# Query projections in 32 bits for all heads, and the maxima of the scores as a tree that begins while the last score tile is in PSUM

## The chip, the cores and the metric

One Trainium2 chip, eight cores. Each core runs the same program on its own batch element, and no core talks to another. A core has TensorE (PE, matrix products into PSUM), VectorE (DVE), ScalarE (ACT), GpSimd (POOL) and SyncE (SP, which here only starts transfers). The metric is the device time in microseconds of the slowest core.

## What is computed

A block of three residual steps on x (8 x 64 x 512): cross-attention to a context of 1601 keys, a state-space mixer, and a mixture of eight low-rank experts. Only the first is touched:

```python
q = (layernorm(x) @ q_proj_w.T)   # 32 heads of 128
k = (ctx @ k_proj_w.T)            # 8 key heads of 128, each serves 4 query heads
v = (ctx @ v_proj_w.T)
q, k = rmsnorm(q, q_norm_w), rmsnorm(k, k_norm_w)
scores = q @ k.T / sqrt(128) + mask
x = x + (softmax(scores) @ v) @ o_proj_w.T
```

## The kernel before

`cross_attention` handles the 8 key heads one after another (loop `for s in range(U)`, once for each engine, L569 to L626 on TensorE). A head's four query heads and 64 tokens stand side by side as 256 columns (`QC`). Keys run along partitions in 13 tiles of 128 (`KT`), the last with 65 valid rows. Most products are made in half precision from a high and a low part of each operand, with three products for one (`split3`, L399 to L403).

The order of each engine's instructions is written out by hand, and semaphores tie the engines together. In the turn of head s, TensorE makes the scores of head s in seven pairs of tiles (`scores(s, p)`), and between them the keys of head s+1 (`keys(i)`), value tiles (`vals(i)`), the query of head s+1 (`query`), its transpose (`turn_query`), then the output product of head s-1 (`values(s - 1, h)`), the transposes for the maxima (`turn_maxima`, `spread_maxima`) and the squares of the next keys. VectorE takes each pair of score tiles out of PSUM into `S` (`evacuate`, L863), writes the low parts of keys and values (`fill`, L818 and L823), normalises the next query (`query_normed`, L843, which writes `qs`), reduces the scores over the 13 tiles (`maximum`, L872, writes `mx`), reduces the transposed maxima to one number for each column (`overall`, L887, writes `top`), and takes the spread maximum off the scores (`subtract`, L894). ScalarE makes the exponentials and high parts. GpSimd makes the reciprocal root of the key norms (`power`, L1025), the low part of the probabilities (`low`, L290), the low part of the squares of the keys (`low_squares`, L1020), and the sums of the exponentials (`total`, L298 to L310: adds of 1536, 768 and 256 elements in a partition).

Two places matter here. `turn_query(s + 1)` (L459) waits for `qs_ok`, and TensorE runs its queue strictly in order. And the queries differ: heads 0 and 1 (`WHOLE_QUERIES`) are projected in 32 bits from `xT` and `wq_st` (L452, 8 products); the other six in half precision (L446, 24 products) from `x_parts` and `wq_parts`. The parts of the weights are made in `wq_split`, by one cast on ScalarE (L695) and two differences of 1024 elements on VectorE (L831), before and after `overall`. The staging buffer holds one head's weights, so their transfer waits for the splits. Value tiles and keys share three PSUM banks (`pF`): a new fill waits until VectorE has written the low part of the third before it.

Of the kernel before, what the change touches and what calls it, by code (L numbers as in the profile page):

```python
# [4 lines left out]
F32 = mybir.dt.float32  # L5
# [174 lines left out]
WO_HOMES = 10  # L180
WHOLE_QUERIES = 2


def cross_attention(nc, keep, home, mixer, x, ctxT, maskT, wq, wkv, wo, norm_w):
    with ExitStack() as ctx:
# [26 lines left out]
        o_all = sb("o_all", [P, KV_HEADS, QC], F32)  # L212
        mx = sb("mx", [P, QC], F32)
        top = sb("top", [P, 2], F32)
        psum_p = sb("psum_p", [P, QC], F32)
# [32 lines left out]
        for slot in range(2):  # L248
            for part in (w_h, w_l):
# [3 lines left out]

        wq_stage = wq_st[:, 0, :, :]
        wq_parts = wq_st[:, 1, :, :].rearrange("p k c -> p (k c)").bitcast(F16).rearrange("p (a k c) -> p a k c", a=2, k=KC)
        x_parts = sb("x_parts", [P, 2, KC, TOK], F16)

        pF = [acc] + [pb(f"pF{i}", [P, 512]) for i in range(1, 3)]
# [6 lines left out]
         z_ok, rk_ok, s_ok, s_out, mx_ok, idt, mt_ok, top_ok, mb_ok, sub_ok, exp_ok, ph_ok, pl_ok, pl_pool, pl_last, sum_ok, pv_ok, part_ok, den_ok, o_ok,  # L265
         q_ok, qss_ok, qms_ok, qrs_ok, qs_ok, qt_ok, qhi_ok, qlo_ok, wo_made, v_hi, v_lo, x_hi, x_lo, wq_hi, wq_lo) = [sem(n) for n in (
             "folded consts nw_in nw_ok x_in mask_in ctx_hi ctx_lo w_hi w_lo proj fill_hi fill_lo sql_ok ss_ok zr_ok zt_ok "
             "z_ok rk_ok s_ok s_out mx_ok idt mt_ok top_ok mb_ok sub_ok exp_ok ph_ok pl_ok pl_pool pl_last sum_ok pv_ok part_ok den_ok o_ok "
             "q_ok qss_ok qms_ok qrs_ok qs_ok qt_ok qhi_ok qlo_ok wo_made v_hi v_lo x_hi x_lo wq_hi wq_lo").split()]
        ctx_in = [sem(f"ctx_in{n}") for n in range(len(CTX_JOBS))]  # L270
# [46 lines left out]
        def _(sp):  # L317
# [11 lines left out]
            def load_wq(s):  # L329
                if s == WHOLE_QUERIES:  # L330
                    sp.wait_ge(q_ok, 1)
                elif s > WHOLE_QUERIES:
                    sp.wait_ge(wq_lo, 2 * (s - WHOLE_QUERIES))
                slot = 1 if s == 1 else 0
                sp.dma_start(wq_st[:, slot, :, :], wq[s]).then_inc(wq_in[slot], 16)

# [30 lines left out]
            for g in range(2, 6):  # L367
                if g < 4:
                    sp.wait_ge(wq_lo, 2 * (U - WHOLE_QUERIES))
                else:  # L370
                    sp.wait_ge(q_ok, U)
                load_wo(g)
# [26 lines left out]
        def _(pe):  # L399
# [33 lines left out]
            def query(s):  # L433

                if s < WHOLE_QUERIES:
                    pe.wait_ge(wq_in[s], 16)
                else:
                    pe.wait_ge(x_lo, 1)
                    pe.wait_ge(wq_lo, 2 * (s - WHOLE_QUERIES + 1))
                wait(pe, qlo_ok, s)  # L440
                wait(pe, z_ok, s)
                if s >= WHOLE_QUERIES:
                    for k in range(KC):
                        for j, (u, v) in enumerate(((0, 0), (0, 1), (1, 0))):
                            for h in range(2):
                                mm = pe.matmul(pq[half_rows(h), :], x_parts[:, u, k, :], wq_parts[:, v, k, h * 2 * HD:(h + 1) * 2 * HD],  # L446
                                               start=k == 0 and j == 0, stop=k == KC - 1 and j == 2)
                    mm.then_inc(q_ok, 1)
                    return
                for k in range(KC):  # L450
                    for h in range(2):
                        mm = pe.matmul(pq[half_rows(h), :], xT[:, k, :], wq_st[:, s % 2, k, h * 2 * HD:(h + 1) * 2 * HD],  # L452
                                       start=k == 0, stop=k == KC - 1)
                mm.then_inc(q_ok, 1)
# [194 lines left out]
        def _(act):  # L649
# [41 lines left out]

            def wq_split(s):
                act.wait_ge(wq_in[0], 16 * s)
                act.wait_ge(q_ok, s)
                act.activation(wq_parts[:, 0, :, :], wq_stage, ACT.Copy, scale=S_W).then_inc(wq_hi, 1)  # L695

            def query_squares(s):
# [47 lines left out]
            gather_squares(0)  # L745
            act.activation(x_parts[:, 0, :, :], xT[:, :, :], ACT.Copy, scale=S_CTX).then_inc(x_hi, 1)

            for s in range(U):
                ahead = s + 1 < U

                def keys(i):
                    if ahead:
                        fill(("K", s + 1, i))

                def vals(i):
                    if i < len(value_jobs(s)):
                        fill(("V",) + value_jobs(s)[i])

                if s:
                    for job in value_jobs(s - 1)[2:]:  # L760
                        fill(("V",) + job)
                    high(s - 1, 0)
                if ahead:
                    query_squares(s + 1)
                if s + 2 < U:
                    wq_split(s + 2)
# [24 lines left out]
        def _(dve):  # L791
# [35 lines left out]

            def wq_split(s, half):
                dve.wait_ge(wq_hi, s - WHOLE_QUERIES + 1)
                rows = slice(half * KC // 2, (half + 1) * KC // 2)  # L830
                dve.scalar_tensor_tensor(out=wq_parts[:, 1, rows, :], in0=wq_stage[:, rows, :], scalar=S_W, in1=wq_parts[:, 0, rows, :],  # L831
                                         op0=ALU.mult, op1=ALU.subtract).then_inc(wq_lo, 1)

            def query_mean(s):
                wait(dve, qss_ok, s + 1)
                wait(dve, qrs_ok, s)
                scale = 1.0 if s < WHOLE_QUERIES else S_CTX * S_W
                dve.tensor_scalar(q_ms[:, :], q_ss[:, :], 1.0 / (HD * S_Q * S_Q), EPS * scale ** 2 / (S_Q * S_Q), ALU.mult, ALU.add).then_inc(qms_ok, 1)

# [16 lines left out]
            def evacuate(s, p):  # L856
# [11 lines left out]
                ins.then_inc(s_out, 1)  # L868

            def maximum(s):  # L870
                wait(dve, s_out, 7 * (s + 1))
                dve.tensor_reduce(mx[:, :], S[:, s % 2, :, :].rearrange("p t q -> p q t"), AX.X, ALU.max).then_inc(mx_ok, 1)  # L872

            def first_maxima(s):

                dve.wait_ge(mt_ok, s)
                dve.wait_ge(s_out, 7 * s + 6)
                dve.tensor_reduce(mx[:, :], S[:, s % 2, 0:KT - 1, :].rearrange("p t q -> p q t"), AX.X, ALU.max).then_inc(folded, 1)

            def last_maxima(s):  # L880
                dve.wait_ge(folded, 1)
                dve.wait_ge(s_out, 7 * U)
                dve.tensor_tensor(mx[:, :], mx[:, :], S[:, s % 2, KT - 1, :], ALU.max).then_inc(mx_ok, 1)

# [23 lines left out]
            for j in range(4):  # L908
# [36 lines left out]
            norms(0)  # L945
            dve.wait_ge(x_hi, 1)
            dve.scalar_tensor_tensor(out=x_parts[:, 1, :, :], in0=xT[:, :, :], scalar=S_CTX, in1=x_parts[:, 0, :, :],
                                     op0=ALU.mult, op1=ALU.subtract).then_inc(x_lo, 1)
            dve.wait_ge(mask_in, 32)

            for s in range(U):
# [19 lines left out]
                evacuate(s, 3)  # L971
                if s == 0:
                    wq_split(s + 2, 0)
                if s > 1:
                    output(s - 2)
                evacuate(s, 4)
                keys(0)
                evacuate(s, 5)
                keys(1)
                if not ahead:  # L980
                    first_maxima(s)
                evacuate(s, 6)
                if not s:
                    keys(2)
                if ahead:
                    query_normed(s + 1)
                    maximum(s)
                else:
                    last_maxima(s)
# [5 lines left out]
                if s + 2 < U:  # L995
                    wq_split(s + 2, 1 if s == 0 else 0)
# [4 lines left out]
                if 0 < s < U - 2:  # L1001
                    wq_split(s + 2, 1)
                subtract(s, 0)
# [780 lines left out]
```

## Time and profile before

| | us |
|---|---|
| median of three timed runs | 398.94 (398.47 to 399.53) |
| span of the profiled execution, slowest core | 389.7 |
| median less that span (launch and end) | 9.2 |
| TensorE busy in the span | 362.6 (93%) |
| VectorE busy | 301.0 (77%) |
| ScalarE busy | 182.1 (47%) |
| GpSimd busy | 212.2 (54%) |
| attention stage | about 0 to 279 |
| mixer and experts | about 279 to 387 |

The profile gives no time of its own for the profiled execution beyond its span, so the median stands in the table. The span runs from a core's first instruction to its last. A row of the timeline gives the start, the duration (which counts a wait for a memory port in), the engine, the line and the tiles. A bracket says how long the engine had been idle and what ended that.

### The profile page before, as it was taken

To read this page: it belongs to the slowest core of one execution; us is meant where nothing else is said; L and a number is where in the kernel's file an instruction comes from. 1 tells how busy PE (TensorE), PEld (TensorE's weight loads), DVE (VectorE), ACT (ScalarE), POOL (GpSimd) and SP (SyncE) were. 2 spreads that over 40 slices of the span, in tenths; PEclk is the share of its full clock that TensorE was granted. 3 is DMA by queue.
4 is the path that set the end of the run, shared out by engine and by line. 5 is a ranking of instruction groups with operands and counts; after the bars stand their busy time and mean duration, and the time that the engine had idled before them with its cause. 6 is when DMAs were issued, how large, how long until landed. Compare 5 with 4: busy or idle time off the path is not lost. (4 is left out here: it accounts for less than half of the span.)

```text
span 389.7 us, 7565 instructions; the slowest of 8 cores (377.1 to 389.7 us)
## 1 busy us (share of the span) xinstructions
PE 362.6 (93%) x2951; PEld 248.6 (64%) x2951; DVE 301.0 (77%) x560; ACT 182.1 (47%) x332; POOL 212.2 (54%) x201
## 2 busy tenths in 40 slices
PE   5989988989989989989998999999996999999996
PEld 4555676678677678677687688465753344444574
DVE  3772898797999798899799796985557677777852
ACT  3663834917915825934833734324055633333210
POOL 0115415599797797798698696601105444444520
PEclk9899999999999999999999999999998788888888
DMA  7968007003007003004103700999999999960000
GB/s 177 295 184 278 2 2 217 0 2 109 0 3 217 0 3 109 1 2 155 62 2 108 209 8 11 294 318 341 336 336 338 333 341 338 330 233 1 2 0 15
DMA packets 12672, 55.62 MB, mean 143 GB/s; under 512 B 2782, under 2 KB 6302, under 8 KB 9566
## 3 DMA queue, kind: packets, MB, share of 16 engines
q1 hardware_dynamic: 12638, 55.15, 44.2%
q8 instruction: 24, 0.39, 0.4%
q14 instruction: 10, 0.08, 0.1%
HBM read 55.01 MB, written 0.13 MB: 142 GB/s over the span
## 5 line engine op out<-in xcount | busy, mean ns | idle before, releaser
L290 POOL TENSOR_TENSOR p_l<-S,p_h 128x1792 f16<-128x1792 f32 (+2 forms) x15 | 48.6, 3241 | 30.5 <-ACT p_h L725 30.5
L863 DVE SCALAR_TENSOR_TENSOR S<-pS,rk,mask 128x256 f32<-128x256 f32 x104 | 44.7, 475 | 21.2 <-PE pS L402 17.0
L402 PE MATMUL pF<-w_h,context 128*128 128x256 f16 (+1 forms) x288 | 50.4, 273 | 3.7 <-DVE values L823 3.7
L1020 POOL TENSOR_TENSOR keys<-keys 128x400 f16<-128x400 f32 (+1 forms) x32 | 31.3, 980 | 27.9 <-ACT keys L681 27.9
L872 DVE TENSOR_REDUCE mx<-S 128x256 f32<-128x3328 f32 x7 | 41.8, 5975 | 0.0
L402 PE MATMUL pS<-qh,keys 128*128 128x256 f16 x208 | 40.7, 273 | 1.1 <-DVE S L863 1.0
L402 PE MATMUL pF<-context,w_h 128*128 128x400 f16 (+1 forms) x160 | 40.2, 333 | 0.9 <-DVE xT L119 0.9
L402 PE MATMUL pF<-w_l,context 128*128 128x256 f16 (+1 forms) x144 | 39.3, 273 | 0.0
L719 ACT ACTIVATE S<-S,lnb 128x1792 f32<-128x1792 f32 (+3 forms) x18 | 27.5, 1532 | 23.8 <-DVE S L894 23.8
L402 PE MATMUL pO<-p_h,values 128*128 128x256 f16 x208 | 36.9, 273 | 0.0
L402 PEld LDWEIGHTS pF<-w_h,context 128*128 128x128 f16 (+1 forms) x288 | 28.6, 99 | 7.8 <-DVE values L823 4.7
L894 DVE TENSOR_TENSOR S<-S,pO 128x1792 f32<-128x1792 f32 (+3 forms) x18 | 30.1, 1684 | 2.8 <-PE pO L501 2.8
L402 PE MATMUL pO<-p_l,values 128*128 128x256 f16 x104 | 28.3, 273 | 0.0
L402 PE MATMUL pS<-ql,keys 128*128 128x256 f16 x104 | 28.3, 272 | 0.0
L402 PE MATMUL acc<-context,w_h 128*128 128x400 f16 (+1 forms) x96 | 25.2, 345 | 2.9 <-DVE context L796 2.9
L1025 POOL TENSOR_TENSOR rk<-z,half 128x13 f32<-128x13 f32 x8 | 19.6, 2450 | 13.5 <-DVE z L853 13.5
L402 PE MATMUL pF<-context,w_l 128*128 128x400 f16 (+1 forms) x80 | 26.5, 331 | 0.0
L1581 DVE SCALAR_TENSOR_TENSOR m_cv<-m_tr,prm,m_cv 128x63 f32<-128x63 f32 (+2 forms) x96 | 25.0, 320 | 1.8 <-DVE m_cv L1573 0.5
L725 ACT ACTIVATE p_h<-S 128x1792 f16<-128x1792 f32 (+3 forms) x18 | 25.7, 1435 | 0.1
L831 DVE SCALAR_TENSOR_TENSOR wq_st<-wq_st 128x1024 f16<-128x1024 f32 x12 | 24.6, 2051 | 0.0
L402 PEld LDWEIGHTS pS<-qh,keys 128*128 128x128 f16 x208 | 20.3, 97 | 6.6 <-DVE S L863 2.3
L402 PEld LDWEIGHTS pO<-p_h,values 128*128 128x128 f16 x208 | 20.3, 98 | 3.9 <-issue 1.6
(286 smaller groups left out, 843.2 us busy)
## 6 DMA issues: line engine op xcount, KB each, us to landing
wq_st<-wq_dram SPq DMA_DIRECT2D x8, 1024.0 KB, 7.0
context<-win_dram SPq DMA_DIRECT2D x2, 2560.0 KB, 19.6
keys<-win_dram SPq DMA_DIRECT2D x2, 2560.0 KB, 26.6
values<-win_dram SPq DMA_DIRECT2D x2, 2560.0 KB, 20.3
m_win<-win_dram SPq DMA_DIRECT2D x2, 2560.0 KB, 22.8
wq_st<-wo_dram SPq DMA_DIRECT2D x8, 512.0 KB, 11.4
w_st<-wkv_dram SPq DMA_DIRECT2D x7, 512.0 KB, 5.0
w_st<-wo_dram SPq DMA_DIRECT2D x4, 512.0 KB, 11.1
```

Source lines behind the costliest of these rows:

```text
L290: eng.tensor_tensor(p_l[:, s % 2, t0:t1, :], S[:, s % 2, t0:t1, :], p_h[:, s % 2, t0:t1, :], ALU.subtract).then_inc(done, 1)
L402: mm = pe.matmul(out, u, v, start=first and j == 0, stop=final and j == 2)
L719: act.activation(S[:, s % 2, t0:t1, :], S[:, s % 2, t0:t1, :], ACT.Exp, bias=lnb[:, 0:1]).then_inc(exp_ok, 1)
L725: act.activation(p_h[:, s % 2, t0:t1, :], S[:, s % 2, t0:t1, :], ACT.Copy).then_inc(ph_ok, 1)
L831: dve.scalar_tensor_tensor(out=wq_parts[:, 1, rows, :], in0=wq_stage[:, rows, :], scalar=S_W, in1=wq_parts[:, 0, rows, :], op0=ALU.mult, o ...
L863: ins = dve.scalar_tensor_tensor(out=S[:, s % 2, t, :].rearrange("p (r q) -> p r q", r=REP), in0=bank[:, t % 2, :].rearrange("p (r q) -> p ...
L872: dve.tensor_reduce(mx[:, :], S[:, s % 2, :, :].rearrange("p t q -> p q t"), AX.X, ALU.max).then_inc(mx_ok, 1)
L894: dve.tensor_tensor(v, v, pO[s % 2][:, 1, :].unsqueeze(1).to_broadcast([P, t1 - t0, QC]), ALU.subtract).then_inc(sub_ok, 1)
L1020: pool.tensor_tensor(sq_l[:, c0:c0 + w], sq_f[:, c0:c0 + w], sq_h[:, c0:c0 + w], ALU.subtract).then_inc(sql_ok, 1)
L1025: pool.tensor_tensor(rk[:, s % 2, 0:KT], z[:, s % 2, 0:KT], half[:, 0:KT], ALU.pow).then_inc(rk_ok, 1)
L1581: i = dve.scalar_tensor_tensor(out=cv[:, g % 2, j, m:], in0=tr[:, g % 2, j, 0:TOK - m], scalar=tap, in1=cv[:, g % 2, j, m:], op0=ALU.mult, ...
```

## The change

All eight heads are projected in 32 bits: `wq_split`, `x_parts`, `wq_parts` and their semaphores are gone, and the weights of the queries alternate between two buffers. The reduction over the tiles is replaced by elementwise maxima of two operands: tiles 0 to 5 with 6 to 11 as soon as these twelve are out of PSUM (`fold_twelve`), then three with three (`fold_six`), then two of 256 elements (`fold_tail`; the second one takes in the last tile), then one more (`maximum`).

```diff
@@ query weights, SyncE
-                if s == WHOLE_QUERIES:
-                    sp.wait_ge(q_ok, 1)
-                elif s > WHOLE_QUERIES:
-                    sp.wait_ge(wq_lo, 2 * (s - WHOLE_QUERIES))
-                slot = 1 if s == 1 else 0
-                sp.dma_start(wq_st[:, slot, :, :], wq[s]).then_inc(wq_in[slot], 16)
+                wait(sp, q_ok, s - 1)
+                sp.dma_start(wq_st[:, s % 2, :, :], wq[s]).then_inc(wq_in[s % 2], 16)
@@ maxima, VectorE
+            def fold_twelve(s):
+                dve.wait_ge(s_out, 7 * s + 6)
+                T = S[:, s % 2, :, :]
+                dve.tensor_tensor(mxt[:, :, :], T[:, 0:6, :], T[:, 6:12, :], ALU.max).then_inc(folded, 1)
+
+            def fold_six(s):
+                dve.wait_ge(folded, 4 * s + 1)
+                dve.tensor_tensor(mxt[:, 0:3, :], mxt[:, 0:3, :], mxt[:, 3:6, :], ALU.max).then_inc(folded, 1)
+
+            def fold_tail(s):
+                dve.wait_ge(folded, 4 * s + 2)
+                dve.tensor_tensor(mxt[:, 0, :], mxt[:, 0, :], mxt[:, 1, :], ALU.max).then_inc(folded, 1)
+                dve.wait_ge(s_out, 7 * (s + 1))
+                dve.tensor_tensor(mxt[:, 2, :], mxt[:, 2, :], S[:, s % 2, KT - 1, :], ALU.max).then_inc(folded, 1)
+
             def maximum(s):
-                wait(dve, s_out, 7 * (s + 1))
-                dve.tensor_reduce(mx[:, :], S[:, s % 2, :, :].rearrange("p t q -> p q t"), AX.X, ALU.max).then_inc(mx_ok, 1)
...
+                wait(dve, mt_ok, s)
+                dve.wait_ge(folded, 4 * (s + 1))
+                dve.tensor_tensor(mx[:, :], mxt[:, 0, :], mxt[:, 2, :], ALU.max).then_inc(mx_ok, 1)
```

VectorE in the turn of head 3, from the sixth pair of score tiles to the subtraction. Names: `S<-pS` is an evacuation, `keys` the low part of a key tile, `qs` the normalised query, `mx` the maxima, `ql` the low part of the query, `top` the overall maximum. Before:

```order
L863 SCALAR_TENSOR_TENSOR S<-pS,rk,mask 128x256 [waits s_ok]
L863 SCALAR_TENSOR_TENSOR S<-pS,rk,mask 128x256
L818 SCALAR_TENSOR_TENSOR keys<-pF,keys 128x400 [waits fill_hi]
L863 SCALAR_TENSOR_TENSOR S<-pS,rk,mask 128x256 [waits s_ok]
L843 TENSOR_TENSOR qs<-pQ,q_rs 128x256 [waits qt_ok,qrs_ok]
L872 TENSOR_REDUCE mx<-S 128x256 [waits s_out]
L818 SCALAR_TENSOR_TENSOR keys<-acc,keys 128x400 [waits fill_hi]
L818 SCALAR_TENSOR_TENSOR keys<-pF,keys 128x401 [waits fill_hi]
L848 SCALAR_TENSOR_TENSOR ql<-pQ,nwp,qh 128x256 [waits qhi_ok]
L831 SCALAR_TENSOR_TENSOR wq_st<-wq_st 128x1024 [waits wq_hi]
L887 TENSOR_REDUCE top<-pO 128x2 [waits mt_ok]
```

The same place in the changed kernel (`mxt` is the tree's tile):

```order
L825 SCALAR_TENSOR_TENSOR S<-pS,rk,mask 128x256 [waits s_ok]
L825 SCALAR_TENSOR_TENSOR S<-pS,rk,mask 128x256
L835 TENSOR_TENSOR mxt<-S 128x1536 [waits s_out]
L787 SCALAR_TENSOR_TENSOR keys<-pF,keys 128x400 [waits fill_hi]
L839 TENSOR_TENSOR mxt<-mxt 128x768 [waits folded]
L825 SCALAR_TENSOR_TENSOR S<-pS,rk,mask 128x256 [waits s_ok]
L843 TENSOR_TENSOR mxt<-mxt 128x256 [waits folded]
L845 TENSOR_TENSOR mxt<-mxt,S 128x256 [waits s_out]
L805 TENSOR_TENSOR qs<-pQ,q_rs 128x256 [waits qt_ok,qrs_ok]
L850 TENSOR_TENSOR mx<-mxt 128x256 [waits folded,mt_ok]
L787 SCALAR_TENSOR_TENSOR keys<-acc,keys 128x400 [waits fill_hi]
```

Four maxima now stand ahead of the instruction that writes `qs`; the reduction stood behind it. The two splits of `wq_st` are gone.

TensorE at the query products of a later head, before:

```order
L538 MATMUL pO<-psum_hl,ones_h 128x256 [waits part_ok]
L539 MATMUL pO<-psum_hl,ones_h 128x256
L446 MATMUL pQ<-wq_st,x_parts 64x256 [waits qlo_ok,z_ok,wq_lo,x_lo]
L446 MATMUL pQ<-wq_st,x_parts 64x256 x23
L402 MATMUL pF<-context,w_h 128x400 [waits w_lo,fill_lo]
```

And now:

```order
L515 MATMUL pO<-psum_hl,ones_h 128x256 [waits part_ok]
L516 MATMUL pO<-psum_hl,ones_h 128x256
L429 MATMUL pQ<-wq_st,xT 64x256 [waits z_ok,qlo_ok,wq_in1]
L429 MATMUL pQ<-wq_st,xT 64x256 x7
L391 MATMUL pF<-context,w_h 128x400 [waits w_lo,fill_lo]
```

The place is the same; eight products stand where there were 24, and they wait for the transfer instead of the splits. The rest of TensorE's order, `turn_query` (L459) among it, is unchanged.

## Rows read from the trace of the kernel before

**Rows 1.** The cores: span from first to last instruction, mean granted TensorE clock.

```profile
core 0: 380.0 us, clock 0.995
...
core 5: 389.7 us, clock 0.948
```

**Rows 2.** Stretches of core 5: busy time by engine, granted clock, DMA share, GB/s.

```profile
core 5: us, PE busy (x) PEld busy (x) DVE busy (x) ACT busy (x) POOL busy (x), PEclk, DMA share, GB/s
150.00:180.00 30.00, 28.73 (x268) 22.71 (x266) 26.88 (x33) 17.56 (x28) 25.11 (x15) 1.00 0.06 23
300.00:390.00 90.00, 86.17 (x588) 45.04 (x588) 59.56 (x207) 31.00 (x79) 34.07 (x73) 0.80 0.54 180
```

**Rows 3.** TensorE's waits from 20 to 285 us: in total, times, longest.

```profile
PE pO L501 <- DVE top L887: 6.8, 6, 1.3
PE pF L402 <- DVE values L823: 3.7, 4, 1.1
...
PE pO L495 <- DVE mx L883: 0.8, 1, 0.8
```

**Rows 4.** Timeline of TensorE: start, duration, line, tiles; head 0, then head 3.

```profile
48.83 0.44 PE L459 MATMUL pQ<-ident,qs 128*128 128x128 f32 x2
...
56.99 0.43 PE L501 MATMUL pO<-ident,top 128*128 128x128 f32 x2 [0.77 <-DVE top L887]
...
124.27 1.50 PE L446 MATMUL pQ<-wq_st,x_parts 128*64 128x256 f16 x24
...
136.79 0.38 PE L459 MATMUL pQ<-ident,qs 128*128 128x128 f32 x2
...
141.92 0.38 PE L495 MATMUL pO<-ident,mx 128*128 128x128 f32 x2
...
153.34 1.50 PE L446 MATMUL pQ<-wq_st,x_parts 128*64 128x256 f16 x24
```

**Rows 5.** The same, the 32-bit query products of head 1.

```profile
36.88 1.95 PE L452 MATMUL pQ<-wq_st,xT 128*64 128x256 f32 x16
```

**Rows 6.** Timeline of VectorE in the turn of head 3.

```profile
133.63 0.86 DVE L863 SCALAR_TENSOR_TENSOR S<-pS,rk,mask 128x256 f32<-128x256 f32 x2
...
135.36 0.41 DVE L843 TENSOR_TENSOR qs<-pQ,q_rs 128x256 f32<-128x256 f32 x1
135.69 5.99 DVE L872 TENSOR_REDUCE mx<-S 128x256 f32<-128x3328 f32 x1
...
142.94 2.76 DVE L831 SCALAR_TENSOR_TENSOR wq_st<-wq_st 128x1024 f16<-128x1024 f32 x1
```

**Rows 7.** Timeline of GpSimd in the same turn; the last row is of head 6.

```profile
134.03 3.11 POOL L290 TENSOR_TENSOR p_l<-S,p_h 128x1536 f16<-128x1536 f32 x1 [0.42 <-ACT p_h L725]
137.09 0.95 POOL L1020 TENSOR_TENSOR keys<-keys 128x400 f16<-128x400 f32 x1
...
139.28 3.46 POOL L298 TENSOR_TENSOR S<-S 128x1536 f32<-128x1536 f32 x1
142.81 1.82 POOL L300 TENSOR_TENSOR S<-S 128x768 f32<-128x768 f32 x1
144.71 1.59 POOL L302 TENSOR_TENSOR S<-S 128x256 f32<-128x256 f32 x1
...
234.21 0.72 POOL L302 TENSOR_TENSOR S<-S 128x256 f32<-128x256 f32 x1
```

**Rows 8.** Timeline of VectorE: instructions with two inputs in SBUF, GpSimd idle.

```profile
42.03 1.22 DVE L831 SCALAR_TENSOR_TENSOR wq_st<-wq_st 128x1024 f16<-128x1024 f32 x1
...
256.75 0.42 DVE L883 TENSOR_TENSOR mx<-mx,S 128x256 f32<-128x256 f32 x1
...
263.29 1.22 DVE L290 TENSOR_TENSOR p_l<-S,p_h 128x1024 f16<-128x1024 f32 x1 [0.40 <-ACT p_h L725]
```

**Rows 9.** Two early stretches of TensorE: busy, granted clock, DMA share, GB/s.

```profile
8.00:12.00 4.00, 3.21 (x10) 0.57 1.01 299
12.00:36.00 24.00, 21.34 (x177) 1.00 0.87 260
```

**Rows 10.** Timeline of TensorE, the first key tile.

```profile
8.52 0.83 PE L402 MATMUL acc<-context,w_h 128*128 128x400 f16 x2 [2.65 <-DVE context L796]
```

More of the change, by code:

```diff
@@ L180 @@
 WO_HOMES = 10
-WHOLE_QUERIES = 2
 def cross_attention(nc, keep, home, mixer, x, ctxT, maskT, wq, wkv, wo, norm_w):
@@ L213, in cross_attention @@
         mx = sb("mx", [P, QC], F32)
+        mxt = sb("mxt", [P, 6, QC], F32)
         top = sb("top", [P, 2], F32)
@@ L251, in cross_attention @@
         wo_home += wo_home[0:WO_PIECES - len(wo_home)]
-        wq_stage = wq_st[:, 0, :, :]
-        wq_parts = wq_st[:, 1, :, :].rearrange("p k c -> p (k c)").bitcast(F16).rearrange("p (a k c) -> p a k c", a=2, k=KC)
-        x_parts = sb("x_parts", [P, 2, KC, TOK], F16)
         pF = [acc] + [pb(f"pF{i}", [P, 512]) for i in range(1, 3)]
@@ L265, in cross_attention @@
          z_ok, rk_ok, s_ok, s_out, mx_ok, idt, mt_ok, top_ok, mb_ok, sub_ok, exp_ok, ph_ok, pl_ok, pl_pool, pl_last, sum_ok, pv_ok, part_ok, den_ok, o_ok,
-         q_ok, qss_ok, qms_ok, qrs_ok, qs_ok, qt_ok, qhi_ok, qlo_ok, wo_made, v_hi, v_lo, x_hi, x_lo, wq_hi, wq_lo) = [sem(n) for n in (
+         q_ok, qss_ok, qms_ok, qrs_ok, qs_ok, qt_ok, qhi_ok, qlo_ok, wo_made, v_hi, v_lo) = [sem(n) for n in (
              "folded consts nw_in nw_ok x_in mask_in ctx_hi ctx_lo w_hi w_lo proj fill_hi fill_lo sql_ok ss_ok zr_ok zt_ok "
              "z_ok rk_ok s_ok s_out mx_ok idt mt_ok top_ok mb_ok sub_ok exp_ok ph_ok pl_ok pl_pool pl_last sum_ok pv_ok part_ok den_ok o_ok "
-             "q_ok qss_ok qms_ok qrs_ok qs_ok qt_ok qhi_ok qlo_ok wo_made v_hi v_lo x_hi x_lo wq_hi wq_lo").split()]
+             "q_ok qss_ok qms_ok qrs_ok qs_ok qt_ok qhi_ok qlo_ok wo_made v_hi v_lo").split()]
         ctx_in = [sem(f"ctx_in{n}") for n in range(len(CTX_JOBS))]
@@ L367, in _ @@
             for g in range(2, 6):
[L368 to L371, printed above, removed]
+                sp.wait_ge(q_ok, U - 1 if g < 4 else U)
                 load_wo(g)
@@ L433, in query @@
             def query(s):
[L435 to L439, printed above, removed]
+                pe.wait_ge(wq_in[s % 2], 16 * (s // 2 + 1))
                 wait(pe, qlo_ok, s)
                 wait(pe, z_ok, s)
[L442 to L449, printed above, removed]
                 for k in range(KC):
@@ L690, in fill @@
                                    ACT.Copy, scale=S_KV / (S_CTX * S_W)).then_inc(fill_hi, 1)
[L692 to L695, printed above, removed]
             def query_squares(s):
@@ L745, in _ @@
             gather_squares(0)
-            act.activation(x_parts[:, 0, :, :], xT[:, :, :], ACT.Copy, scale=S_CTX).then_inc(x_hi, 1)
             for s in range(U):
@@ L764, in _ @@
                     query_squares(s + 1)
-                if s + 2 < U:
-                    wq_split(s + 2)
                 keys(0)
@@ L826, in fill @@
                                              op0=ALU.mult, op1=ALU.subtract).then_inc(fill_lo, 1)
[L828 to L832, printed above, removed]
             def query_mean(s):
@@ L836, in query_mean @@
                 wait(dve, qrs_ok, s)
-                scale = 1.0 if s < WHOLE_QUERIES else S_CTX * S_W
-                dve.tensor_scalar(q_ms[:, :], q_ss[:, :], 1.0 / (HD * S_Q * S_Q), EPS * scale ** 2 / (S_Q * S_Q), ALU.mult, ALU.add).then_inc(qms_ok, 1)
+                dve.tensor_scalar(q_ms[:, :], q_ss[:, :], 1.0 / (HD * S_Q * S_Q), EPS / (S_Q * S_Q), ALU.mult, ALU.add).then_inc(qms_ok, 1)
             def query_normed(s):
@@ L868, in evacuate @@
                 ins.then_inc(s_out, 1)
-            def maximum(s):
-                wait(dve, s_out, 7 * (s + 1))
-                dve.tensor_reduce(mx[:, :], S[:, s % 2, :, :].rearrange("p t q -> p q t"), AX.X, ALU.max).then_inc(mx_ok, 1)
[L874 to L883, printed above, removed]
+            def fold_twelve(s):
[10 more added lines that the diff above has]
+                dve.tensor_tensor(mxt[:, 2, :], mxt[:, 2, :], S[:, s % 2, KT - 1, :], ALU.max).then_inc(folded, 1)
+            def maximum(s):
+                wait(dve, mt_ok, s)
+                dve.wait_ge(folded, 4 * (s + 1))
+                dve.tensor_tensor(mx[:, :], mxt[:, 0, :], mxt[:, 2, :], ALU.max).then_inc(mx_ok, 1)
             def overall(s):
@@ L945, in _ @@
             norms(0)
-            dve.wait_ge(x_hi, 1)
-            dve.scalar_tensor_tensor(out=x_parts[:, 1, :, :], in0=xT[:, :, :], scalar=S_CTX, in1=x_parts[:, 0, :, :],
-                                     op0=ALU.mult, op1=ALU.subtract).then_inc(x_lo, 1)
             dve.wait_ge(mask_in, 32)
@@ L971, in _ @@
                 evacuate(s, 3)
-                if s == 0:
-                    wq_split(s + 2, 0)
                 if s > 1:
@@ L978, in _ @@
                 evacuate(s, 5)
+                fold_twelve(s)
                 keys(1)
-                if not ahead:
-                    first_maxima(s)
+                fold_six(s)
                 evacuate(s, 6)
@@ L984, in _ @@
                     keys(2)
+                fold_tail(s)
                 if ahead:
                     query_normed(s + 1)
-                    maximum(s)
-                else:
-                    last_maxima(s)
+                maximum(s)
                 if s:
@@ L994, in _ @@
                     query_low(s + 1)
-                if s + 2 < U:
-                    wq_split(s + 2, 1 if s == 0 else 0)
                 overall(s)
@@ L1000, in _ @@
                     w_split(s + 4)
-                if 0 < s < U - 2:
-                    wq_split(s + 2, 1)
                 subtract(s, 0)
```

## The prediction

> **What bounds the kernel now.** I read first the spans of the cores, then the stretches of the slowest core, then TensorE's waits, and last the three engines' instructions in one turn of the head loop, side by side. The slowest core's span is 389.7 us, another's is 380.0 [rows 1]; the median of the timed runs, 398.94 us, is 9.2 us above the longer span, and I keep that difference. From 150 to 180 us TensorE is busy 28.73 of 30 us, VectorE 26.88, GpSimd 25.11 [rows 2]. So TensorE paces the attention stage, and its order is fixed: what it waits for is added to the time, and what VectorE saves is worth only what TensorE waits for VectorE. Those waits are small [rows 3]: 6.8 us in six pieces at the spread of the maxima (until `overall` has written `top`), 3.7 us in four pieces of about 0.9 for a value tile's low part, and 0.8 us at the last head's maxima. One turn of the loop takes 29.07 us (query products at 124.27, and again at 153.34 [rows 4]). After 300 us the slowest core runs at a granted clock of 0.80 [rows 2]; that stage is not touched and only starts later.
>
> **The change, term by term.**
>
> *Queries.* Six heads leave 24 half-precision products for eight 32-bit ones, which the trace counts as 16. A group of 24 takes 1.50 us [rows 4], a group of 16 takes 1.95 us [rows 5]. That is 0.45 us on TensorE for each of six heads, all on the path: **+2.7 us**. The reloads of the weights now run two heads ahead of their use, and no transfer is late. ScalarE loses a 128x2048 cast in each of six turns; its next step waits for TensorE's key tile in any case, so I count nothing. VectorE loses two splits in each turn, at 143 us one of 2.76 us [rows 6]. They stand ahead of `overall` and `subtract`, and it is they that make `top` late. So the waits at the spread go, 6.8 us in all, unless something else takes their place, and two of the four waits for value tiles, those behind the second pair of weight splits, go too: **-1.8 us**.
>
> *The maxima.* The reduction takes 5.99 us [rows 6]. It is replaced by five elementwise maxima: one of 1536 elements, one of 768 and three of 256. No row has the first; rows with both inputs in SBUF are 1.22 us for 1024 and 0.42 us for 256 [rows 8], a slope of 1.04 ns an element, so about 1.75, 0.95 and three times 0.42. With the 0.08 us that neighbours overlap this is 3.6 us alone, against 5.9 for the reduction. The Trainium skill (VectorE: DVE Perf Modes, on the perf-mode tiers) has both `tensor_reduce` and 32-bit `tensor_tensor` at one element a cycle. By that the reduction of 3328 elements would be about 3.6 us by an estimate from the page's fixed part, and the tree would save nothing; the row of 5.99 us decides.
>
> *Where it stands.* The reduction came after `query_normed`, which writes `qs`; four of the five maxima now come before it. TensorE's next step but a key tile, `turn_query`, waits for `qs`. In the turn shown, `qs` is written from 135.36, done at 135.77, and TensorE takes it at 136.79 [rows 4, 6]: a slack of 1.0 us. Behind `turn_query` everything on TensorE is queued.
>
> *What the maxima meet.* GpSimd works on its own chain in this very place: the low part of the probabilities from 134.03 for 3.11 us, two low squares, the first of 0.95 us, then the 1536-element sum of 3.46 us [rows 7]. Under the reduction these run at their plain length. Under a split, which like the new maxima has two inputs in SBUF, they do not. The split alone takes 1.22 us [rows 8]; started at 142.94, just behind GpSimd's 768-element sum (142.81 for 1.82, so until 144.63), it takes 2.76 and ends at 145.70, 1.07 us after that sum [rows 6, 7]. GpSimd's next sum of 256, issued at 144.71, then ends at 146.30, 0.6 us after the split; in another turn, with no split, it is 0.72 us long [rows 7]. So each waits out the other's whole instruction and they take turns, and a waiting engine goes before a neighbour of the one that has just finished. The Trainium skill (SBUF — State Buffer, on who interferes with whom) says that a VectorE instruction with two SBUF inputs contends with GpSimd's reads, and that `tensor_reduce` never does; by that rule this change trades a free instruction for five that collide, as the rows have it.
>
> *The turn worked through*, with the times of the turn shown. The sixth pair of score tiles is evacuated from 133.63 to 134.49 [rows 6]. The 1536 maximum is issued at 134.5 but GpSimd has read since 134.03 and ends at 137.14. The maximum then runs 1.6 us, to 138.7. The first low square waited since 137.1 and runs to 139.6; meanwhile VectorE evacuates a key tile. The 768 maximum runs to 140.4, the second low square to 141.3; meanwhile the last score tile is evacuated. The first 256 maximum ends at 141.6. GpSimd's 1536 sum has waited and takes 3.4 us, to 145.0. The second 256 maximum ends at 145.2, and `qs` is there at 145.65. TensorE could have gone on at 136.79; it waits **8.9 us**. The final maximum is done at 147.4, well before TensorE needs it (it has 4.9 us of other products between `turn_query` and the maxima, from 137.0 to 141.92 [rows 4]), so the spread is not waited for. A turn thus grows by 8.9 - 1.2 (the mean of the five waits at the spread after head 0) + 0.45 = 8.15 us. Nothing else moves against TensorE: the low probabilities are started by ScalarE after the second key tile, and the evacuations by the score tiles, both at fixed distances from TensorE, so that the same collision comes back in each turn.
>
> *The sum.* Heads 1 to 5: 5 x 8.15 = 40.7. Head 6 had no wait at the spread: 9.35. Head 0 meets no long GpSimd work, only low squares; its `turn_query` at 48.83 [rows 4] moves to about 52.2, and its spread at 56.99 to about 58.6: +1.6. Value tiles -1.8. Head 7 has no `query_normed` and no contention, and its wait for the maxima goes: -0.8. Together **+49.0 us**.
>
> *The clock.* Waits of 8.9 us are new to this kernel. The longest one now is 2.65 us, before the first key tile at 8.52, and after it the granted clock is 0.57 from 8 to 12 us, and 1.00 after that [rows 9, 10], between the levels of 1.2 and 2.4 GHz and near the lower. The 3.5 us from 8.52 to 12 would have been 0.57 times as long at the upper level, so it lost 1.5 us. Bounds for one long wait: 0 (the clock stays up, as it does over waits of 1.2 us) and 3 (twice the loss). I take the one measured, as the new waits are longer still: 6 x 1.5 = **+9.0 us**.
>
> Total: 389.7 + 49.0 + 9.0 = 447.7, plus 9.2 around the span: **457 us**.
>
> **Rivals.**
>
> *A: the sum of 1536 comes after the second 256 maximum.* The two 256 maxima are neighbours, and GpSimd's sum reaches its place only 0.3 us ahead of the second. If VectorE keeps its turn, `qs` comes 3.3 us sooner, six times: 457 - 19.8 = 437. The split that ends between two of GpSimd's instructions speaks against it. Head 1 has no output step in its way, so there the 1536 maximum may also slip in ahead of GpSimd; that alone is -3.3.
>
> *B: no taking of turns for these instructions.* Then the maxima take their plain length: 1.7 + 0.5 + 0.9 + 0.4 + 0.7 + 0.4 from 134.4 puts `qs` at 139.0, 2.2 us late. A turn grows by 2.2 - 1.2 + 0.45 = 1.45, five times 7.3, head 6 by 2.65, head 0 by 0.5, less 2.6 for value tiles and the last head: +7.9, so 407. So even without the collision the order makes it slower. Against B: the split's 2.76 for 1.22.
>
> *C: faster.* As B, and the stage after 300 us is given its full clock, since TensorE is less loaded ahead of it. The core at 380.0 us shows what that is worth: 9.7 us. Then 398.9 + 7.9 - 9.7 = 397. It decides only if the attention stage grows by less than 9.7 us. For it: only some cores have the low clock. Against it: the low clock comes in a stage that is itself dense, 20 us after attention ended.
>
> *D: full collision, and the later stage at its full clock:* 457 - 9.7 = 447.
>
> *E: the change only shifts work:* if all four maxima were hidden behind the 1.0 us of slack the result would be 398.9 + 2.7 - 6.8 - 2.6 = 392; 3.2 us of plain length do not fit in it, so I give it next to nothing.
>
> **How the numbers follow.** Forecast 0.60, A 0.12, D 0.12, B 0.09, C and E 0.04 together, still slower than 466 us 0.03. The range 430 to 466 takes in the forecast with the clock's loss from 0 (448) to a little over the one measured, A and D; B and the faster cases stay out. Faster by over 0.3% (what a measurement of this kernel can tell from no change): 0.04; within 0.3%: 0.01; slower: 0.95.
>
> **What would show it.** Right: TensorE waits at `turn_query` for `qs`, some 9 us six times; the 1536 maximum has a record of over 4 us (its wait counted in) and one of the two 256 ones of over 3 us; no TensorE wait at the spread; TensorE's busy share in attention near 0.75; a turn of about 37 us, or 39 with the clock; clock below 1.00 after each wait. Wrong: maxima of 1.75, 0.95 and 0.42 us (B), a turn of 34 us (A), a clock of 1.00 throughout (448 us), or a 32-bit query group that is not 1.95 us long.

## The result, and the profile after

The changed kernel takes **458.12 us** (median of 4 runs, 455.80 to 459.00), the kernel before 399.11 (398.47 to 399.53) in the same comparison. The ratio is 1.149, with a 95% interval of 1.1436 to 1.1543: 59 us slower. The prediction was 457.0.

The experiments ran on three chips; the chip of this first comparison is not on record. On the second of the three nearly every execution of every kernel had some cores at a granted clock of 0.81 from early on (the kernel before took 409 us there), so times of that chip are compared only with each other.

The page of the changed kernel, its head, TensorE's row, the clock in 40 slices, and the slowest core:

```profile
span 457.2 us, 7473 instructions; the slowest of 8 cores (450.9 to 457.2 us)
...
PE 391.2 (86%) x2903; PEld 259.6 (57%) x2903; DVE 307.1 (67%) x578; ACT 171.8 (38%) x325; POOL 213.3 (47%) x201
...
PEclk9899898888959887987988598879899997899999
```

The execution took 459.0 us for a span of 457.2, so only 1.8 us lie around the span. TensorE has 48 matmul records fewer than before and is busy 29 us longer: the products are the same or fewer, but they run at a lower clock. The two digits 5 are slices in which a long wait ends (at 131.29 and 256.83 us).

TensorE's waits from 20 to 340 us (engine, what it waited for: us in total, times, longest), to be held against [rows 3]:

```profile
PE pQ L436 <- DVE qs L805: 49.6, 7, 8.2
...
PE pF L391 <- DVE values L792: 0.9, 1, 0.9
```

The wait for `top` is gone, the one at the last head's maxima too, and of four waits for value tiles one is left. In their place stands the wait for `qs`. In the timeline it is the bracket at the end of each `turn_query`:

```profile
53.34 0.44 PE L436 MATMUL pQ<-ident,qs 128*128 128x128 f32 x2 [3.36 <-DVE qs L805]
...
91.01 0.69 PE L436 MATMUL pQ<-ident,qs 128*128 128x128 f32 x2 [7.51 <-DVE qs L805]
...
174.34 0.69 PE L436 MATMUL pQ<-ident,qs 128*128 128x128 f32 x2 [7.67 <-DVE qs L805]
...
298.05 0.69 PE L436 MATMUL pQ<-ident,qs 128*128 128x128 f32 x2 [7.87 <-DVE qs L805]
```

Behind a long wait the pair of transposes takes 0.69 us in place of 0.44. VectorE in the turn that ends at 174.34:

```profile
163.21 4.49 DVE L835 TENSOR_TENSOR mxt<-S 128x1536 f32<-128x1536 f32 x1
...
168.11 1.21 DVE L839 TENSOR_TENSOR mxt<-mxt 128x768 f32<-128x768 f32 x1
...
169.63 0.76 DVE L843 TENSOR_TENSOR mxt<-mxt 128x256 f32<-128x256 f32 x1
170.32 3.63 DVE L845 TENSOR_TENSOR mxt<-mxt,S 128x256 f32<-128x256 f32 x1
173.88 0.41 DVE L805 TENSOR_TENSOR qs<-pQ,q_rs 128x256 f32<-128x256 f32 x1
174.21 1.69 DVE L850 TENSOR_TENSOR mx<-mxt 128x256 f32<-128x256 f32 x1
```

and GpSimd in the same stretch:

```profile
162.99 3.10 POOL L286 TENSOR_TENSOR p_l<-S,p_h 128x1536 f16<-128x1536 f32 x1 [0.43 <-ACT p_h L697]
166.04 4.07 POOL L977 TENSOR_TENSOR keys<-keys 128x400 f16<-128x400 f32 x2
170.08 3.59 POOL L294 TENSOR_TENSOR S<-S 128x1536 f32<-128x1536 f32 x1
```

The 1536 maximum is issued 0.2 us after GpSimd has begun its low part and ends 1.6 us after that has ended. A maximum of 256 elements, issued 0.24 us after GpSimd's sum of 1536, lasts 3.63 us and ends 0.28 us after it; in head 0, with no such sum, the same line takes 0.41. Last, TensorE's clock around that wait (stretch, its length, PE busy, granted clock, DMA share, GB/s):

```profile
161.00:163.00 2.00, 2.00 (x13) 0.81 0.00 0
...
167.00:169.00 2.00, 0.00 (x0) 1.00 0.00 0
...
171.00:173.00 2.00, 0.00 (x0) 0.50 0.00 0
...
175.00:177.00 2.00, 2.00 (x12) 0.50 0.00 0
177.00:179.00 2.00, 2.00 (x17) 0.85 0.00 0
...
183.00:185.00 2.00, 2.00 (x40) 1.00 0.00 0
...
191.00:193.00 2.00, 2.00 (x16) 0.81 0.04 8
```

There are two losses. The clock falls to 0.50 (1.2 GHz) within the wait and stays there for some 3 us of work behind it. Later in the same turn, with TensorE fully busy, it is 0.81. The attention stage grew from 279.1 us (first transposes of the later stage) to 355.5: 76.4 us. The later stage shrank from 110.6 to 101.7 us, and its clock, taken over the whole stage, rose from 0.83 to 0.95.

### The profile page after: what moved, and what is told of

Read it like the earlier page. It is cut to its first block and busy times, and to the rows that moved or that the text cites. A ratio compares the mean times of both kernels' runs of the same rounds, so it can differ in the third digit from the quotient of the medians.

```text
span 457.2 us, 7473 instructions; the slowest of 8 cores (450.9 to 457.2 us)
## 1 busy us (share of the span) xinstructions
PE 391.2 (86%) x2903; PEld 259.6 (57%) x2903; DVE 307.1 (67%) x578; ACT 171.8 (38%) x325; POOL 213.3 (47%) x201
## 5 line engine op out<-in xcount | busy, mean ns | idle before, releaser
L391 PE MATMUL pF<-w_h,context 128*128 128x256 f16 (+1 forms) x288 | 66.0, 326 | 0.9 <-DVE values L792 0.9
L977 POOL TENSOR_TENSOR keys<-keys 128x400 f16<-128x400 f32 (+1 forms) x32 | 43.8, 1374 | 28.3 <-ACT keys L658 28.3
L436 PE MATMUL pQ<-ident,qs 128*128 128x128 f32 x16 | 5.0, 411 | 49.6 <-DVE qs L805 49.6
L391 PE MATMUL pF<-w_l,context 128*128 128x256 f16 (+1 forms) x144 | 46.9, 326 | 0.0
L391 PE MATMUL pS<-qh,keys 128*128 128x256 f16 x208 | 45.2, 293 | 0.8 <-DVE S L825 0.8
L391 PE MATMUL pF<-context,w_h 128*128 128x400 f16 (+1 forms) x160 | 44.6, 364 | 1.1 <-DVE xT L119 1.1
L391 PEld LDWEIGHTS pF<-w_h,context 128*128 128x128 f16 (+1 forms) x288 | 34.3, 119 | 9.3 <-DVE values L792 1.2
L835 DVE TENSOR_TENSOR mxt<-S 128x1536 f32<-128x1536 f32 x8 | 30.2, 3774 | 0.3
L854 DVE TENSOR_REDUCE top<-pO 128x2 f32<-128x256 f32 x8 | 3.4, 424 | 38.5 <-PE pO L472 38.5
L665 ACT ACTIVATE values<-pF 128x512 f16<-128x512 f32 (+1 forms) x20 | 11.0, 552 | 44.4 <-PE pF L391 44.4
```

The lines of the kernel that those rows point to most:

```text
L391: mm = pe.matmul(out, u, v, start=first and j == 0, stop=final and j == 2)
L665: act.activation(v_h[0:rows, a % 2, 2 * i:2 * i + nt, :], bank[0:rows, 0:nt * 2 * HD].rearrange("p (t c) -> p t c", c=2 * HD), ACT.Copy, s ...
L835: dve.tensor_tensor(mxt[:, :, :], T[:, 0:6, :], T[:, 6:12, :], ALU.max).then_inc(folded, 1)
L977: pool.tensor_tensor(sq_l[:, c0:c0 + w], sq_f[:, c0:c0 + w], sq_h[:, c0:c0 + w], ALU.subtract).then_inc(sql_ok, 1)
```

## The experiments

**The query projections alone.** The reduction and its place are restored.

```diff
                 evacuate(s, 5)
-                fold_twelve(s)
                 keys(1)
-                fold_six(s)
+                if not ahead:
+                    first_maxima(s)
                 evacuate(s, 6)
...
-                fold_tail(s)
                 if ahead:
                     query_normed(s + 1)
-                maximum(s)
+                    maximum(s)
+                else:
+                    last_maxima(s)
```

> The 32-bit queries alone; the reduction stays where and as it was. My theory (the tree is the whole loss, the queries cost 0.45 us in each of six turns and free VectorE of the splits): TensorE waits at the spread and at two value tiles go (-8.6 us), the products cost +2.7 us, so about 393 us, clearly faster than before, with query groups of 1.95 us. Rival (the 32-bit queries are a good part of the loss, through the clock or through late weights): slower than before, 405 us or more.

385.06 us, the kernel before 392.06 on the same chip; the ratio is 0.9824 (0.9785 to 0.9863). The later stage begins at 271.7 us in place of 279.1. Of the waits that the change speaks of, these are left:

```profile
PE pO L472 <- DVE mx L845: 0.8, 1, 0.8
PE pF L391 <- DVE values L792: 0.5, 1, 0.5
```

This half of the change is a gain of 7.0 us, near the 5.9 us of the sum (2.7 - 6.8 - 1.8), and it is the version that beats both kernels. It was timed twice more.

> The changed kernel with the reduction in its old place and form, thus the 32-bit query projections alone, once more and in more rounds, for a narrower interval. Theory: a ratio of 0.982 to the kernel before, 7 us less. Rival (the first comparison caught the kernel before at its slower times): 0.990 or above.

> The 32-bit query projections alone, on one more chip and in more rounds, beside the changed kernel. Theory: 0.98 to 0.985 of the kernel before where both hold the upper clock in the attention stage, turns of 28.17 and 29.48 us against 29.06 and 31.40. Rival (the gain of the first comparison was its chip's): 0.995 to 1.

On the second chip: 407.92 us against 408.95, too many cores at 0.81 to tell. On the third: 391.46 us in 14 runs, 0.9946 (0.9915 to 0.9977) of the kernel before. That is next to the rival's 0.995 and not the theory's 0.985: on this chip the gain is there, but only 2 us. Part of the rest is the clock. Two neighbouring turns of core 5 on the third chip, with no wait in them (stretch, length, PE busy, granted clock, DMA share, GB/s):

```profile
140.19:169.37 29.18, 29.18 (x250) 0.96 0.11 37
169.37:202.99 33.62, 33.62 (x262) 0.86 0.18 64
```

In the trace from the first chip, where every core was at 1.00 in the attention stage from 20 us on, the same two turns last 28.17 and 29.48 us. Whether the kernel before loses less in this way isn't shown, as it was not traced on the third chip. The run lists point that way: the mean granted clock over all cores there is 0.936 for the queries alone and 0.943 for the kernel before, and 0.948 for both on the first chip.

**The maxima alone.** The kernel before, with the five maxima in the changed order.

```diff
                 evacuate(s, 5)
+                fold_twelve(s)
                 keys(1)
-                if not ahead:
-                    first_maxima(s)
+                fold_six(s)
                 evacuate(s, 6)
...
+                fold_tail(s)
                 if ahead:
                     query_normed(s + 1)
-                    maximum(s)
-                else:
-                    last_maxima(s)
+                maximum(s)
```

> The tree alone, in the order of the changed kernel; the queries of six heads stay in half precision, with their splits. My theory: nearly the whole loss is here, 450 to 458 us, with the same seven waits of TensorE for qs, six of 7 to 9 us. Rival (the loss comes from both parts together): under 435 us.

475.27 us where 450 to 458 was expected, at a mean granted clock of 0.80 to 0.88 on the cores, so the size isn't compared. The wait is: seven times and 44.5 us in all. As the queries alone are faster than the kernel before, the loss belongs to the maxima.

```profile
PE pQ L460 <- DVE qs L844: 44.5, 7, 7.2
```

**`qs` written ahead of the maxima.**

```diff
                 evacuate(s, 5)
+                if ahead:
+                    query_normed(s + 1)
                 fold_twelve(s)
...
                 fold_tail(s)
-                if ahead:
-                    query_normed(s + 1)
                 maximum(s)
```

> The changed kernel with the instruction that writes qs moved from behind the fourth maximum to just ahead of the first. My theory (two things add up, the place of qs and the taking of turns): the wait for qs goes, but the maxima are done no sooner, about 5 us after TensorE wants them, so waits of about 5 us stand at the transposes of the maxima: 430 to 442 us. Rival (the place of qs is all): about 396 us, as then nothing waits.

414.49 us in the profiled execution, at a high clock on all cores, and so below the 430 to 442 that was expected; the others took 431 to 434, with part of the cores at 0.81. The wait for `qs` is gone, and the records stay as long as they were: the line of the second 256 maximum has 414, 3644 and 3646 ns as its shortest, median and longest. TensorE now waits in two smaller pieces, for a key's low part and for the maxima:

```profile
PE pF L391 <- DVE keys L787: 12.7, 6, 2.1
PE pO L472 <- DVE mx L850: 9.2, 6, 2.6
```

That is 3.65 us a turn where I had expected 5, and a turn of 33.30 us where the queries alone have 28.17. Still it is 22 us slower than the kernel before (392.06 on this chip). So the order sets how much of the collision TensorE feels, and does not cause it.

**All maxima where the reduction stood.**

```diff
                 evacuate(s, 5)
-                fold_twelve(s)
                 keys(1)
-                fold_six(s)
                 evacuate(s, 6)
...
-                fold_tail(s)
                 if ahead:
                     query_normed(s + 1)
+                fold_twelve(s)
+                fold_six(s)
+                fold_tail(s)
                 maximum(s)
```

> The changed kernel with all five maxima where the reduction stood, behind query_normed. Theory (the maxima and GpSimd's instructions wait each other out): the wait for qs is gone, the maxima still have their long records, and TensorE waits for the last of them at the transposes of the maxima and for what VectorE does behind them, 3 to 5 us a turn as in the run with the query's scaling moved ahead of the 1536 maximum (3.65 us): 410 to 420 us. Rival (the order alone is to blame, the maxima are short once they are behind query_normed): no wait, and 385 us or less, as with the reduction.

451.70 us on the second chip, where the changed kernel takes 479.80 and the queries alone 407.92. The absolute figure was written for a chip at full clock and is missed; the order of the three is the theory's. The second 256 maximum has a median of 3.65 us here too, and TensorE waits for the maxima, up to 4.9 us where its clock is high:

```profile
PE pO L472 <- DVE mx L850: 18.3, 6, 4.9
```

Even in the reduction's own place the tree is the worse of the two, by 44 us. The waits shown are 18.3 of them; the rest isn't taken apart, and the slowest core was at 0.81 through most of the stage.

**A shorter sum on GpSimd.**

```diff
-            eng.tensor_tensor(T[:, 0:6, :], T[:, 0:6, :], T[:, 6:12, :], ALU.add).then_inc(sum_ok, 1)
+            eng.tensor_tensor(T[:, 0:1, :], T[:, 0:1, :], T[:, 6:7, :], ALU.add).then_inc(sum_ok, 1)
```

> The changed kernel with GpSimd's first sum cut from 1536 to 256 elements; this leaves most of the exponentials out of the denominators of heads 0 to 5. My theory (each waits out the other's whole instruction): the second 256 maximum's record falls from 3.63 to about 0.9 us, qs comes 2.7 us sooner, and the six waits fall from about 7.7 to 5.0 us: 440 us or a little less. Rival (VectorE is slowed by something else, such as the shape or the new tile): the record and the time stay, 458 us.

The record and the wait fall as the theory had it:

```profile
L845 DVE TENSOR_TENSOR mxt<-mxt,S x8: 414/939/942, 51.2 to 317.1; 128x256 f32<-128x256 f32 x8
```

```profile
PE pQ L436 <- DVE qs L805: 33.0, 7, 5.7
```

The time was expected at 440 us or a little less and is 453.38; the changed kernel was not run beside it (458.12 in the first comparison). The clock was 0.81 through nearly the whole later stage, which the theory had not counted, so what the shorter wait is worth in time isn't shown here.

**GpSimd's work cut into pieces.** The last test leaves the work whole: the sum of 1536 elements as six instructions of 256, and in a second kernel the low part of the probabilities in pieces of 256 too.

```diff
-            eng.tensor_tensor(T[:, 0:6, :], T[:, 0:6, :], T[:, 6:12, :], ALU.add).then_inc(sum_ok, 1)
+            for t in range(6):
+                ins = eng.tensor_tensor(T[:, t, :], T[:, t, :], T[:, t + 6, :], ALU.add)
+            ins.then_inc(sum_ok, 1)
```

> The changed kernel with GpSimd's sum of 1536 elements (3.5 us) cut into six instructions of 256, the same work in smaller pieces. Theory (an instruction of VectorE waits for the whole instruction that GpSimd is in, and goes next): the second 256 maximum waits for one piece of some 0.7 us and its record falls from 3.63 to 0.9 to 1.3 us, the wait for qs from 8.4 to 5.5 to 6 us a turn, and the time by 12 to 18 us. Rival (the memory port stays with GpSimd as long as it has work queued, or the two share it by bytes): the record stays near 3.6 us, and with six fixed costs in place of one the time is the same as the changed kernel's or longer.

> As the run before, and the 1536-element low part of the probabilities on GpSimd cut into pieces of 256 too. Theory: the 1536 maximum waits for one piece only, its record falls from 4.2 to 4.5 us to about 2.2 us, the wait for qs to 3 to 4 us a turn, and the time by 20 to 30 us against the changed kernel; still slower than the queries alone. Rival: both long records stay, and the time with them.

> The changed kernel as it is, beside the two runs with GpSimd's instructions cut, on their chip. Theory: 455 to 480 us as on the two chips before, with waits of 8.4 us for qs where the clock is 1.00 ahead of them and 7.2 where it is 0.81. Rival: none; it is the measure for the others.

On one chip, with the kernel before at 393.12 us: the changed kernel 455.93; the sum cut 438.92, ratio 1.1166 (1.1111 to 1.1221); both cut 414.55, ratio 1.0514 (1.0448 to 1.058). The second 256 maximum and GpSimd's sum, sum cut (first fence: line, shortest, median and longest ns; second: timeline of core 3):

```profile
L847 DVE TENSOR_TENSOR mxt<-mxt,S x8: 411/940/942, 52.5 to 306.3; 128x256 f32<-128x256 f32 x8
```

```profile
162.95 0.94 DVE L847 TENSOR_TENSOR mxt<-mxt,S 128x256 f32<-128x256 f32 x1
```

```profile
162.71 4.67 POOL L295 TENSOR_TENSOR S<-S 128x256 f32<-128x256 f32 x6
```

and with both cut, the 1536 maximum and the waits:

```profile
L840 DVE TENSOR_TENSOR mxt<-S x8: 1758/2061/2186, 46.4 to 279.9; 128x1536 f32<-128x1536 f32 x8
```

```profile
PE pQ L441 <- DVE qs L810: 16.6, 7, 3.4
```

VectorE waits for one piece, 0.5 us, and goes next, though GpSimd has four or five more queued. This decides between the two rivals: the engines take turns by whole instructions. It was expected to save 12 to 18 us and 20 to 30; it saved 17 and 41. The second is more than I gave it, as the wait fell to 2.2 us a turn (not 3 to 4), and the clock falls less often. Two waits of core 5, with the pair of transposes behind each (0.44 us at a clock of 1.00, 0.69 at 0.50):

```profile
221.59 0.44 PE L441 MATMUL pQ<-ident,qs 128*128 128x128 f32 x2 [1.87 <-DVE qs L810]
253.31 0.69 PE L441 MATMUL pQ<-ident,qs 128*128 128x128 f32 x2 [2.23 <-DVE qs L810]
```

Over all eight cores the clock fell to 0.50 behind 1 of 29 waits of 1.51 to 2.03 us, behind 9 of 15 waits of 2.18 to 2.46 us, and behind all 12 of 3.29 to 3.36 us. The pair alone does not tell: in some cases it takes 0.44 us and the clock falls 1 us later.

The Trainium skill (SBUF — State Buffer, Who interferes with whom) has the shared ports as an exclusive lock for a whole instruction; these traces agree, with 3.63 us for a maximum of 0.41 behind one long instruction and 0.94 behind a short one.

**The wait filled with products,** for the clock. Beside it ran the changed kernel again.

```diff
             def turn_query(s):
+                if s > 1:
+                    wait(pe, o_ok, 2 * (s - 2))
+                    keep_clock(pe, pO[(s - 1) % 2][:, 1, :], ident, 24)
                 wait(pe, qs_ok, s + 1)
```

> The changed kernel with 24 more products of 128x128 (about 5.9 us at the upper clock level) put in front of turn_query in heads 2 to 7, into a bank that is free there, so that TensorE works through most of its 7.7 us wait for qs instead of standing still. They add nothing to the path as long as they are shorter than the wait. Theory (the waits themselves bring the low granted clock, 0.50 behind them and 0.81 for half a turn after): the clock of the attention stage comes back to 1.00 or near it, the remaining wait is 1 to 2 us a turn, and the time falls by the clock's share of the stage's growth, some 25 to 30 us: about 430 us. The later stage may then show 0.80 again, which would put it at 438. Rival (the 0.81 comes from how busy the engines are, whatever the waits): it stays at 0.81 for half of each turn, and with 5.9 us more work it is 455 to 462 us.

> The changed kernel as it is, to stand beside the others on their chip. Theory: as before, 458 us, or about 450 on a chip where the kernel before is at 392, with the same wait of 7.7 us for qs in each turn and a granted clock of 0.50 and 0.81 in parts of each turn. Rival (the clock's loss belongs to the first chip): clock 1.00 in the attention stage and 425 to 435 us.

471.96 us against 479.80: 8 less, where the theory had some 28. (Both stand above what was written for a chip at full clock.) The theory holds for the 0.50 only in part, and falls for the 0.81. First the 0.50. The changed kernel, core 0, where the clock is 1.00 ahead of the wait (timeline, then stretches):

```profile
216.04 0.69 PE L436 MATMUL pQ<-ident,qs 128*128 128x128 f32 x2 [8.43 <-DVE qs L805]
...
256.95 0.69 PE L436 MATMUL pQ<-ident,qs 128*128 128x128 f32 x2 [8.42 <-DVE qs L805]
```

```profile
208.00:210.00 2.00, 0.00 (x0) 1.00 0.02 4
...
214.00:216.00 2.00, 0.00 (x0) 0.50 0.00 0
216.00:218.00 2.00, 1.96 (x9) 0.50 0.00 0
...
220.00:222.00 2.00, 2.00 (x12) 0.55 0.00 0
222.00:224.00 2.00, 2.00 (x20) 1.00 0.00 0
```

The wait is 8.43 us there. This turn lasts 40.91 us; with the queries alone the same kind of turn lasts 29.48. The difference is 8.42 for the wait and 3.0 for the slow products behind it. A turn of 39.14 us on core 3 gives 2.5 in the same way. With the wait filled, core 0:

```profile
253.16 0.44 PE L439 MATMUL pQ<-ident,qs 128*128 128x128 f32 x2 [3.08 <-DVE qs L808]
...
289.99 0.44 PE L439 MATMUL pQ<-ident,qs 128*128 128x128 f32 x2 [3.08 <-DVE qs L808]
```

```profile
260.00:320.00 60.00, 56.41 (x488) 1.00 0.33 119
```

The turn is 36.83 us at a clock of 1.00, and 28.17 + 5.5 of dummy products + 3.08 of wait is 36.75: nothing is lost behind this wait. But that is the better case. Of the 18 filled waits on the eight cores that still left TensorE idle for 3.1 us, the clock fell to 0.50 behind 12, the one of core 0 at 213.36 us among them; where a core was at 0.81 and came later, so that only about 0.85 us were left, it never did. So 3.1 us of idle time are still too long to rely on. Now the 0.81. On this chip it was there from 30 to 180 us on the same core, with the wait filled. The queries alone, which have no long wait at all, show it as well, in one execution on core 2 and not on core 0:

```profile
core 0: us, PE busy (x), PEclk, DMA share, GB/s
40.00:100.00 60.00, 58.78 (x505) 1.00 0.19 54
```

```profile
core 2: us, PE busy (x), PEclk, DMA share, GB/s
40.00:100.00 60.00, 59.90 (x445) 0.81 0.17 54
```

A turn lasts 28.17 us on core 0 and 33.88 on core 2. So the 0.81 needs no long wait. Whether long waits make it more frequent, and what calls it up, stays open.

## Why the prediction came out right in its total, and where it was wrong

**The mechanism was right.** Four of five maxima stand ahead of `query_normed`, each waits out GpSimd's instruction, and `turn_query` waits for `qs`. Head 0's wait was put at 3.4 us (3.36). The six others were put at 8.9: they are 8.43 where the clock is 1.00 ahead of them and 7.2 to 8.2 where TensorE itself comes late at 0.81. The two long records are there as named (4.49 and 3.63 us), and no wait at the spread. Rival A (the sum behind the second 256 maximum) and B (plain lengths) are ruled out by those records, E with them. The price of the queries, 1.95 us for a group, held; of the four waits for value tiles three went, where two were forecast.

**The step that failed is the clock**, the term of 9.0 us. From the transposes at 53.34 us to the end of attention at 355.5 the slowest core takes 302.2 us. The queries alone take 222.9 us for the same part (48.82 to 271.7) at a clock of 1.00. Of the 79.3 us between them 46.2 are the waits (7.51 + 8.16 + 7.67 + 7.30 + 7.71 + 7.87), and 33.1 are products at a low clock. I had 9. Two things were missed. A long wait costs 2.5 to 3.0 us behind it, not 1.5: the row it was taken from is a wait of 2.65 us [rows 10], and these are three times as long. For six waits that makes 15 to 18 us. The other half is the 0.81 in the attention stage, which the trace of before had only in the later stage [rows 2], and for which the sum had nothing. The trace gives the same split directly: over stretches of 1 us, TensorE's busy time times what the granted clock lacks of 1.00 adds up to 16 us where the clock is below 0.75, and to 20 us where it is between 0.75 and 0.97. TensorE's busy share in the stage (252.39 us of the 304 from 36 to 340 us, so 0.83 and not 0.75) and five of the six turns, of 40 to 43 us in place of 39, show the same.

**Two other terms missed the other way.** I held the later stage at the low clock it had before; it got 0.95 over its whole length, where it had 0.83, and took 8.9 us less. That is what rival D had as a case of its own. Whether the waits had a part in that isn't shown: the run with the shorter sum has waits of the same kind, 5 us long, and 0.81 in nearly its whole later stage. And I added 9.2 us around the span, from the median of the runs less the profiled span. In the changed kernel's execution 1.8 us lie around the span, and in the runs of the kernel before on the three chips 1.7 to 2.0. By that the traced execution before took about 391.5 us, some 7 us less than the timed ones, and the 9.2 was mostly this difference between executions.

The account: 457.0, and 18.4 more in the attention stage (76.4 in place of 58.0), 8.9 less in the later one, 7.4 less around the span: 459.1, and the profiled run took 459.0. The 18.4 are a difference too: the clock took 24 us more than its term, the six waits took 7.2 less than theirs (46.2 against 6 x 8.9), and the small terms 1.5 more. So the path and the waits were understood, but the total was near by luck: an error of 24 us in the clock stood against three of 7 to 9 us, in the waits, in the later stage and around the span. On the third chip it was 455.93, on the second 479.80, outside the range of 430 to 466, and the range's upper end had no term for a clock of 0.81 in attention.

## What to carry to other kernels

An instruction's length alone is not its price: a reduction that kept its 5.91 to 6.02 us beside GpSimd in all seven turns was cheaper than five maxima of 3.6 us together that wait out a neighbour's long instructions. Where they must meet, cut the neighbour's long instructions into short ones (3.63 us became 0.94, and 41 us of 63 came back), and keep what another engine waits for ahead of them. For each wait that a change puts on TensorE, add the slow products behind it (2.5 to 3.0 us for one of over 8 us; nothing behind nearly all waits of up to 2 us), and read the term "around the span" from an execution whose own time is known.

## What was not expected of the hardware

- The engine that waits goes before the neighbour's next instruction, however many are queued: six sums of 256 elements let a maximum in after 0.5 us.
- A wait of 8.43 us halves TensorE's clock for 5 us of the work that follows; waits of 2.2 to 2.5 us do it or not (9 of 15), and filling a long wait with products until 3.1 us are left keeps the clock in 6 of 18 cases only.
- The granted clock of 0.81 comes and goes with nothing in these traces to explain it: from 20 to 180 us on cores 2, 3, 6 and 7 of one execution, with cores 0, 1, 4 and 5 at 1.00 meanwhile, in stretches of 10 to 20 us on another chip, and not at all in the attention stage on a third. The Trainium skill (TensorE: Matmul & The Clock Gate, Seeing it yourself) has this ratio as a limit on a whole die, set once a third core of it runs dense products and held while that load lasts. The traces show the level, but not that rule: cores 2 and 3 had it with cores 0 and 1 of their die at 1.00, and it ended at 180 us with TensorE as busy as before (59.90 us of 60 both from 40 to 100 and from 200 to 260 us).
- The 0.81 goes by pairs of cores. With the wait filled, cores 0 and 1 had it until 180 us, 2 and 3 from 140 us to the end, 4 and 5 from 20 to 170 us and again from 260, and 6 and 7 from 100 to 250.
